# Moving the wait for the output weights, their last split, and the loads behind them, in a decoder layer's self-attention

## The edit

Five edits. TensorE's wait for the low parts of all 16 weight blocks goes from ahead of step 0 into `project_out(0)`, in step 1. VectorE's subtractions of blocks 12 and 14 go from ahead of step 0 to behind the second row maximum of tile 0, and GpSimd's of 13 and 15 to behind its spread of Q for tile 1. In step 0 alone, the turn of K of tile 1 goes behind the first projection of tile 2. The eight `load_later` that reuse the raw slots go from ahead of all tiles' `load_x` and `swap_v` to between `load_x(4)` and `swap_v(1)`.

```diff
@@ sync
-            for m in range(SLOTS):
-                sp.wait_ge(w_lo[m % 2], (NU - SLOTS + m) // 2 + 1)
-                load_later(m)
             for n in range(NT):
                 if n + 3 < NT:
                     load_x(n + 3)
+                if n == 1:
+                    for m in range(SLOTS):
+                        sp.wait_ge(w_lo[m % 2], (NU - SLOTS + m) // 2 + 1)
+                        load_later(m)
...
                 swap_v(n)
@@ tensor, project_out(i)
+                if i == 0:
+                    for m in range(2):
+                        pe.wait_ge(w_lo[m], NU // 2)
                 for c in range(C):
@@ tensor, step(i)
                 scores(i)
                 if i > 0:
                     turn_att(i - 1)
-                turn_k(i + 1)
+                if i > 0:
+                    turn_k(i + 1)
                 if two:
...
                     project(i + 2, 0, R[0][:, :])
                 else:
                     pe.wait_ge(v_clipped, NT - 1)
                     project(NT - 1, 2, R[0][:, :])
+                if i == 0:
+                    turn_k(i + 1)
                 turn_q(i + 1)
@@ tensor, ahead of the steps
             pe.wait_ge(v_clipped, 1)
-            for m in range(2):
-                pe.wait_ge(w_lo[m], NU // 2)
             for i in range(NT - 1):
                 step(i)
@@ vector, step(i)
                 row_max_of(i, 1)
+                if i == 0:
+                    weights_lo((12, 14))
                 if two:
                     clip_qk(i + 2, 0)
@@ vector, ahead of the steps
             first(1, chain0)
-            weights_lo((12, 14))
             dve.wait_ge(bias_in, 16)
@@ gpsimd, step(i)
                 spread_k(i + 1)
                 spread_q(i + 1)
+                if i == 0:
+                    weights_lo((13, 15))
                 if two:
                     invert(i + 2)
@@ gpsimd, ahead of the steps
             split_x(2)
-            weights_lo((13, 15))
             for i in range(NT - 1):
```

## The computation

```python
qkv = clip(einsum('bsd,ed->bse', x, Wqkv), -8, 8)
q, k, v = split(qkv, 3)
q, k = layer_norm(q) * qw + qb, layer_norm(k) * kw + kb        # over all 512 columns
scores = q @ k.T / 4 + slopes * (key - query)                  # 32 heads of 16, causal mask
out = softmax(scores) @ v
x = layernorm(x + out @ Wout.T)
```

## Where the time went without the edit

| | |
|---|---|
| time, median of 3 runs | 977.93 us (977.12 to 979.31) |
| profiled execution, its time | 977.36 us |
| its span in the profile | 975.6 us |
| TensorE busy | 930.6 us, 95% |
| VectorE busy | 533.8 us, 55% |
| ScalarE busy | 430.5 us, 44% |
| GpSimd busy | 365.9 us, 38% |
| DMA | 49.94 MB, mean 51 GB/s |

### Profiler output for the unedited kernel

One profiled execution on the slowest core, in us unless ns is written; L12 is line 12 of the kernel. 1 busy time (PEld: TensorE's weight loads), 2 busy tenths in 40 slices (PEclk: granted clock), 3 DMA queues, 4 the chain that ended last, 5 costly groups with the idle time before them and its releaser, 6 DMA issues. The chain is left out here.

```text
span 975.6 us, 14456 instructions
## 1 busy us (share of the span) xinstructions
PE 930.6 (95%) x5184; PEld 758.3 (78%) x5184; DVE 533.8 (55%) x918; ACT 430.5 (44%) x789; POOL 365.9 (38%) x358
## 2 busy tenths in 40 slices
PE   7499999998999999999999999999999799999994
PEld 5488887887788888888888888888887678888883
DVE  6788889785434443443443444344345656555546
ACT  6466667745442433434345245335324214333323
POOL 5577778851513403402412332232132302223312
PEclk9799999999999999999999999999999799999998
DMA  9311110301301101101201201111020041111002
GB/s 337 115 34 33 34 34 23 87 23 56 87 22 44 51 15 43 65 0 43 65 0 43 65 18 48 42 43 43 11 76 11 1 175 44 44 43 43 1 0 86
DMA packets 25546, 49.94 MB, mean 51 GB/s; under 512 B 3488, under 2 KB 3488, under 8 KB 25120
## 3 DMA queue, kind: packets, MB, share of 16 engines
q1 hardware_dynamic: 25504, 49.39, 16.1%
HBM read 43.09 MB, written 2.10 MB: 46 GB/s over the span
## 5 line engine op out<-in xcount | busy, mean ns | idle before, releaser
L1549 POOL TENSOR_TENSOR c_probs<-c_probs,c_mx 128x1024 f32<-128x1024 f32 x16 | 30.5, 1908 | 218.3 <-DVE c_mx L1465 218.3
L1426 DVE TENSOR_TENSOR q_lo<-cR,q_hi 128x512 fp32r<-128x512 f32 x60 | 41.5, 692 | 128.8 <-ACT q_hi L1333 128.8
L59 PE MATMUL cR<-wd_hi,c_ot_lo 128*128 128x512 f32 x256 | 102.2, 399 | 0.0
L59 PE MATMUL eF<-big_hi,x_cols_lo 128*128 128x512 f32 x256 | 99.9, 390 | 1.1 <-PEq L1072 1.1
L61 PE MATMUL cR<-wd_hi,c_ot_hi 128*128 128x512 f32 x256 | 100.7, 393 | 0.0
L60 PE MATMUL cR<-wd_lo,c_ot_hi 128*128 128x512 f32 x256 | 100.4, 392 | 0.0
L61 PE MATMUL eF<-big_hi,x_cols_hi 128*128 128x512 f32 x256 | 99.6, 389 | 0.0
L60 PE MATMUL eF<-big_lo,x_cols_hi 128*128 128x512 f32 x256 | 99.6, 389 | 0.0
L59 PE MATMUL cR<-x_cols_hi,big_lo 128*128 128x512 f32 x240 | 93.7, 391 | 1.5 <-DVE k_lo L1426 1.5
L1333 ACT ACTIVATE q_hi<-cR 128x512 fp32r<-128x512 f32 x60 | 35.9, 598 | 132.0 <-PE cR L61 132.0
L61 PE MATMUL cR<-x_cols_hi,big_hi 128*128 128x512 f32 x240 | 93.7, 391 | 0.0
(11 more groups left out here) (262 smaller groups left out, 2320.1 us busy)
## 6 DMA issues: line engine op xcount, KB each, us to landing
raw<-in_w_q SPq DMA_DIRECT2D x32, 256.0 KB, 2.7
raw<-in_w_d SPq DMA_DIRECT2D x32, 256.0 KB, 2.8
raw<-in_w_e SPq DMA_DIRECT2D x8, 1024.0 KB, 5.4
raw<-in_w_kv SPq DMA_DIRECT2D x16, 256.0 KB, 2.8
v_st<-v_st SPq DMA_DIRECT2D x32, 128.0 KB, 2.3
raw<-in_w_qkv SPq DMA_DIRECT2D x12, 256.0 KB, 4.7
x_tok<-in_x_rows SPq DMA_DIRECT2D x1, 2048.0 KB, 10.7
raw<-in_ctx_cols SPq DMA_DIRECT2D x8, 256.0 KB, 3.7
```

What stands on the lines that cost most here:

```text
L59: nc.tensor.matmul(out, ll, rh, start=start, stop=False)
L1426: return nc.vector.tensor_tensor(dst, src, hi.bitcast(F32), ALU.subtract).then_inc(done, 1)
L1549: nc.gpsimd.tensor_tensor(v2, v2, mx[:].unsqueeze(2).broadcast_to([P, 4 * TH, S]), ALU.subtract).then_inc(shifted, 1)
```

## Expected

TensorE, nearly always busy until 200 us, was to start earlier, with GpSimd's scaling of tile 0 limiting the gain: 4.4 + 0.44 - 2.48 = 2.4 us, so 977.9 - 2.4 = 975.5 us, range 973.4 to 977.2.

## On the chip

The edit hardly moved the run time (-0.21%).

The changed kernel takes 976.04 us (median of 14 runs, 974.18 to 978.65) against 978.78 us (median of 14) of the kernel before: ratio 0.9979, 95% interval 0.9970 to 0.9988. By the ratio that is 2.1 us less, 1.2 to 2.9; the two medians lie 2.7 us apart. Its profiled execution has a span of 974.9 us, and 975.6 before.

What follows compares the result with a forecast made beforehand.

Steps and rivals of the forecast that it cites:

- What releases the scores: Scores of tile 0: without the wait they need q's low part, ended by VectorE at 28.26 us, not 35.85.
- a gain of over 7 us: TensorE's start on the scores of tile 0: 7.6 us earlier, a gain that does not last.
- The mask moves by 4.4 us: VectorE normalizes tile 1 until 34.45 us, then masks tile 0's scores, before at 38.92; the following chain moves 4.4 us.
- GpSimd's scaling ends 2.4 us earlier: Attention of tile 0: first shift 4.4 us earlier, plus 0.44 of filled waiting, less 2.48 of weight splitting.
- the idle 0.44 us that GpSimd's split was to fill: GpSimd's 0.44 us wait in tile 0, to be filled by its moved 2.48 us of weight splitting.
- TensorE comes over 2 us too soon and waits for that scaling: Turn of the attention of tile 0: TensorE arrives over 2 us early, waits for GpSimd's scaling, keeps 2.4 us.
- GpSimd's scaling alone sets the rest: Turn of the attention of tile 0: the end of GpSimd's scaling releases it, so TensorE keeps 2.4 us.
- The 2.4 us stay to the end: After the turn of the attention of tile 0, TensorE's work is unchanged, so about 2.4 us stay.
- The case named against the forecast: Tile 1: eight 256 KB loads hold back the exchange of V some 5 us, time 980 us; no separate chance given.

## Afterwards

### Why the prediction was right in its sum and wrong in some of its steps

The forecast was 2.4 us less, 975.5 us; measured were 976.04 us, 2.1 us less by the ratio of 0.9979 (0.9970 to 0.9988).

The main cause of the gain is that TensorE no longer waits for the output weights ahead of the scores of tile 0: its wait there fell from 12.41 to 5.17 us, and the first turn of the attention came 3.4 us earlier, counted from the end of the prologue. Three kernels kept the moved wait and undid the other edits in turn, and each was still faster than the kernel before: with the splits put back where they were the ratio was 0.9981 (0.9966 to 0.9996), with the turn of K back in its place and GpSimd's split behind its scaling 0.9969 (0.9950 to 0.9988), and with the eight loads behind the exchange of V 0.9965 (0.9944 to 0.9985). The moved wait by itself, without any of the other edits, was not run. What the place of the splits is worth stays open: the turn of the attention of tile 7 came 0.3 us later with the splits put back, less than the 1.1 us by which two executions of the same work differed at that of tile 0.

Point by point:

- **What releases the scores.** The prediction let them go when VectorE ends q's low part, and a gain of over 7 us there not last. So it was: the wait that is left, 5.17 us, ends with that instruction.
- **The mask moves by 4.4 us.** Mis-sized: it moved by 6.6 us, from 15.48 to 8.89 us behind the end of the prologue. VectorE's normalization of tile 1 was taken as fixed, but two of its 2-element instructions had lasted 1.18 us each while GpSimd split weights beside them; without that they took 0.17 and 0.16, and with the splits put back 1.21 each. The Trainium skill, page "SBUF — State Buffer", section "Who interferes with whom", says that VectorE and GpSimd share a port pair, and that an instruction that takes it holds it to its end. This trace agrees: the stalls are about as long as one of GpSimd's two splits (2.48 us for both), and VectorE's own two splits, moved into a stretch where GpSimd is busy, took 3.69 us and not 1.29.
- **GpSimd's scaling ends 2.4 us earlier.** It was 3.4 us: (60.79 + 1.05 - 23.44) - (59.18 + 1.07 - 25.27) = 38.40 - 34.98. The earlier mask gave 2.2 us more. The two instructions that ran beside VectorE's splits took 0.9 us back, and the idle 0.44 us that GpSimd's split was to fill was still 0.31.
- **TensorE comes over 2 us too soon and waits for that scaling.** This step failed. It waited 0.19 us, as little as before. The turned probabilities started (45.49 - 23.44) - (41.92 - 25.27) = 5.4 us earlier, but TensorE was ready for the turn of the attention only 3.4 us earlier. The 2.0 us between were lost to the clock, which the prediction put at nothing: the granted clock was at half (1.2 GHz) for 6.2 us behind a new gap, and the projection of K for tile 2 ran in them. In that part TensorE was busy for 17.83 us at a mean clock of 0.83, and before the change for 15.14 us at 1.00; waits 0.7 us shorter gave some of the 2.7 us back. The gap itself, 2.77 us, came for the most part from the turn of K of tile 1, which now stands behind a projection: ScalarE makes K's affine and split ahead of the exponential, and started on them late. With the turn of K back in its place the gap was 1.07 us.
- **GpSimd's scaling alone sets the rest.** It does not. TensorE's own work and GpSimd's queue came to the turn of the attention at the same time, and the two hang together. With GpSimd's split behind its scaling, the scaling came only 0.5 us earlier and the turn 0.2 us, because GpSimd then stood for 2.30 us for VectorE's statistics of K of tile 2, which TensorE projected at half clock. With idle matmuls that held the clock at 1.0 through that projection, the turn did not move either: the split stretched VectorE's small instructions, and TensorE stood for 1.82 us for VectorE. With both edits the turn moved by 1.9 us, and the kernel took 973.61 us, ratio 0.9950 (0.9936 to 0.9964).
- **The 2.4 us stay to the end.** Not all of what was won stayed: 3.4 us at the turn of the attention of tile 0 were 2.8 at that of tile 7. The case named against the forecast, eight loads of 256 KB ahead of tile 1's exchange of V, happened at a small size: the exchange took 4.8 us to land and not 2.5, and TensorE waited 0.74 us for it, not 5. With the loads behind the exchange it landed in 2.8 us and that wait was gone, but with the loads ahead of it and the splits put back it was gone too (3.6 us), so even this size is that of one execution.

So it was luck that the sum came out near. Along GpSimd's queue, 2.2 us more from the mask stand against 0.9 us of longer instructions, 0.3 us of a wait that stayed and 0.7 us for the exchange. And TensorE had no surplus: where a stretch of 13.2 us ran at half clock, with the turn of K back and GpSimd's split late, the turn of the attention of tile 0 came only 0.6 us earlier than before the change.

### What to carry to other kernels

When a wait is taken from the head of a pipeline, follow each chain that ends at the next point where they join, and price them all: here TensorE's own order and GpSimd's queue ended within 0.2 us of each other, so neither alone was worth moving. Moving a turn that feeds another engine behind a long projection moves the gap to where that engine's result is needed: 2.77 us here, and 1.07 with the turn back, though the timed runs show no gain from putting it back. Look also at what runs beside small instructions on VectorE: work on GpSimd that looks hidden in an idle stretch can stretch them sevenfold, from 0.17 to 1.18 us here.

### What the runs showed of the hardware

The granted clock of TensorE after the gap of 2.77 us was 0.50 for 6.2 us. In the kernel with the turn of K back and GpSimd's split late, after gaps of 1.07, 0.83 and 1.21 us, it was at half for 13.2 us (mean 0.52) although TensorE was busy the whole time. The Trainium skill, page "TensorE: Matmul & The Clock Gate", section "What's actually happening", says that the clock is low by default and that activity releases it; the scores of tile 0 agree (half clock from 30.4 to 34.4 us, then full), but that stretch of 13.2 us differs, and there the measurement decides. Why it stayed low is open.

Idle matmuls in the gaps kept the clock at 1.0 from 25 to 57 us in the kernel that also had GpSimd's split late. With them alone it held until 53 us and then fell, behind a wait of 1.82 us.
